# Decay sums of a scan: one f32 pass, or two f32r passes with a split diagonal operand

## The edit

The step sizes are split into a high half in f32r (ScalarE, a Copy) and the rest (VectorE, a subtraction). GpSimd makes one diagonal tile from each half, so four tiles for a group where there were two, and signals each. TensorE runs two f32r passes into each bank, with a copy of `tri_after` in f32r. The diagonal buffer is twice as large; `a` itself is used as before for the other sums.

```diff
@@ -157,9 +157,9 @@
 
         diagD = sb("diagD", [P, CC, P])
         hTb = part("att", 2, 2, KD * AT, split=True)
-        adiag_at = used["att", "workr"]
-        assert adiag_at + 2 * NH * P <= WORK["workr"]
-        adiag = nc.alloc_sbuf_tensor_at("adiag", [P, 2, NH * P], fp32, offset=base + 4 * adiag_at)
+        asplit = part("att", 2, 2, AG * NH, split=True)
+        adiag = part("att", 2, 2, NH * P, split=True)
+        after_r = part("att", P, split=True)
         xn_a = part("att", AG, DM)
         U = part("att", 2, TAPS - 1 + AT)
         hist = sb("hist", [P, CONVC, TAPS - 1])
@@ -224,8 +224,8 @@
             "pool": ("outer", "gul", "col")}
         ATT_SEMS = {
             "pe": ("hps", "pps", "dtps", "cums", "zps", "xps", "cbps", "segps", "ydps", "offps", "stps", "ytps", "ops"),
-            "act": ("h", "hist", "u", "xc", "eu", "decays", "lx", "tz", "xt", "bt", "ss", "yt", "o"),
-            "dve": ("xn", "conv", "raw", "ab", "a", "cbm", "m", "yoff", "yadd", "state", "yg", "x1", "hl"),
+            "act": ("h", "hist", "u", "xc", "eu", "decays", "lx", "tz", "xt", "bt", "ss", "yt", "o", "ahi", "after"),
+            "dve": ("xn", "conv", "raw", "ab", "a", "alo", "cbm", "m", "yoff", "yadd", "state", "yg", "x1", "hl"),
             "pool": ("ad", "xdt", "xdd", "dec")}
         ffn_s = [{n: sem(f"f{L}_{n}") for names in FFN_SEMS.values() for n in names} for L in range(2)]
         att_s = {n: sem(f"a_{n}") for names in ATT_SEMS.values() for n in names}
@@ -770,6 +770,11 @@
                 dve.wait_ge(S["raw"], nth(f + 1))
                 v.scalar_tensor_tensor(ab, raw, -1.0, raw, ALU.mult, ALU.max).then_inc(S["ab"], 1)
 
+            def step_sizes_lo(f, q):
+                dve.wait_ge(S["ahi"], nth(f + 1))
+                v.tensor_tensor(asplit[:, q, LO, :], a[:, q, :, :].rearrange("p g h -> p (g h)"),
+                                asplit[:, q, HI, :].bitcast(fp32), ALU.subtract).then_inc(S["alo"], 1)
+
             def step_sizes(f, q):
 
                 v.tensor_tensor(a[:, q, :, :], dt[:, q, :, :], negA[:, :].unsqueeze(1).to_broadcast([P, AG, NH]), ALU.mult)\
@@ -837,6 +842,7 @@
                         sizes()
                     ch.wait(sizes.last)
                     step_sizes(f, r)
+                    step_sizes_lo(f, r)
                     conv(f, r, 2)
                 gated(k + 1, 1)
                 if front:
@@ -860,6 +866,7 @@
                 sizes()
             ch.wait(sizes.last)
             step_sizes(0, 0)
+            step_sizes_lo(0, 0)
             conv(0, 0, 2)
             last_factors = Steps(factor, FACTOR, "last")
             rest_of_front(0, 0, last_factors)
@@ -1075,6 +1082,10 @@
                 act.wait_ge(S["ab"], nth(f + 1))
                 s.activation(sp[:, 2, :], sp[:, 1, :], ACT.Exp, scale=-1.0).then_inc(S["eu"], 1)
 
+            def sizes_hi(f, q):
+                act.wait_ge(S["a"], nth(f + 1))
+                s.activation(asplit[:, q, HI, :], a[:, q, :, :].rearrange("p g h -> p (g h)"), ACT.Copy).then_inc(S["ahi"], 1)
+
             def chunk_decays(f, q):
                 act.wait_ge(S["cums"], nth(f + 1))
                 s.activation(decays[:, q, :, :, :].rearrange("p w g h -> p (w g h)"), bank[3][:, 0:3 * AG * NH], ACT.Exp)\
@@ -1097,6 +1108,8 @@
                 if front:
                     conv_in(f, r, 2)
                 gated_t(k)
+                if front:
+                    sizes_hi(f, r)
                 output(k, b, 0)
                 if front:
                     rest_of_front(f, r)
@@ -1127,6 +1140,8 @@
             conv_in(0, 0, 1)
             conv_silu(0, 0, 0)
             conv_in(0, 0, 2)
+            sizes_hi(0, 0)
+            s.activation(after_r, tri_after, ACT.Copy).then_inc(S["after"], 1)
             rest_of_front(0, 0)
             next_gate(0, 0, 1)
             conv_silu(0, 0, 4)
@@ -1207,12 +1222,14 @@
 
             def scan_in(b, q):
 
-                pool.wait_ge(S["a"], nth(b + 1))
+                pool.wait_ge(S["alo"], nth(b + 1))
                 for g in range(AG):
                     pool.wait_ge(S["segps"], nth(2 * (b * AG + g - 1)))
-                    gp.tensor_tensor(adiag[:, g, :].rearrange("p (h l) -> p h l", h=NH),
-                                     tri_incl.unsqueeze(1).to_broadcast([P, NH, P]),
-                                     a[:, q, g, :].unsqueeze(2).to_broadcast([P, NH, P]), ALU.mult).then_inc(S["ad"], 1)
+                    for w in (HI, LO):
+                        gp.tensor_tensor(adiag[:, g, w, :].rearrange("p (h l) -> p h l", h=NH),
+                                         tri_incl.unsqueeze(1).to_broadcast([P, NH, P]),
+                                         asplit[:, q, w, NH * g:NH * (g + 1)].bitcast(fp32).unsqueeze(2).to_broadcast([P, NH, P]),
+                                         ALU.mult).then_inc(S["ad"], 1)
 
             def inputs(k, b, q, g):
 
@@ -1444,11 +1461,13 @@
 
             def decay_sums(k, g):
 
-                pe.wait_ge(S["ad"], nth(k))
+                pe.wait_ge(S["ad"], nth(2 * k))
+                pe.wait_ge(S["after"], nth(1))
                 pe.wait_ge(S["yoff"], nth(k - 1))
                 pe.wait_ge(S["state"], nth(k - 1))
                 for n in range(2):
-                    mm(bank[4 + n][:, :], [(tri_after, adiag[:, g, 512 * n:512 * (n + 1)])]).then_inc(S["segps"], 1)
+                    mm(bank[4 + n][:, :], [(after_r, adiag[:, g, w, 512 * n:512 * (n + 1)]) for w in (HI, LO)])\
+                        .then_inc(S["segps"], 1)
 
             def tokens(k, b, q, g):
 
```

## The computation

```python
def segsum(x):
    T = x.shape[-1]
    mask_strict = jnp.tril(jnp.ones((T, T), bool), k=-1)
    mask_incl = jnp.tril(jnp.ones((T, T), bool), k=0)
    xe = jnp.where(mask_strict, x[..., :, None], 0.0)
    xseg = jnp.cumsum(xe, axis=-2)
    return jnp.where(mask_incl, xseg, -jnp.inf)
...
A_cum = jnp.cumsum(Ac, axis=-1)
Lmat = jnp.exp(segsum(Ac))
CB = jnp.einsum('bclhn,bcshn->bhcls', Cc, Bc)
Y_diag = jnp.einsum('bhcls,bcshp->bhclp', CB * Lmat, Xc)
...
dt = jax.nn.softplus(dt + dt_bias)
A = -jnp.exp(A_log)
y = ssd_scan(x * dt[..., None], A * dt, B_ssm, C_ssm, block_len=CHUNK)
```

## The kernel as it stood

| | us |
|---|---|
| time, median of 3 runs | 757.29 (755.0 to 758.22) |
| time of the profiled execution | 755.69 |
| its span | 753.9 |
| PE busy | 667.7 (89%) |
| PEld busy | 538.8 (71%) |
| DVE busy | 575.7 (76%) |
| ACT busy | 324.3 (43%) |
| POOL busy | 292.6 (39%) |
| adiag by POOL, L1213, 16 x 2.04 | 32.3 |

### One profiled run, no edit

The page is one execution under the profiler, slowest core; times in us unless marked ns, Lnnn a source line. Parts: engine busy times, 40 slices in busy tenths (PEclk is TensorE's granted clock), DMA queues, the critical chain, the costliest instruction groups (busy, mean ns, idle before and its releaser), DMA issues.

```text
span 753.9 us, 12064 instructions
## 1 busy us (share of the span) xinstructions
PE 667.7 (89%) x3728; PEld 538.8 (71%) x3728; DVE 575.7 (76%) x1424; ACT 324.3 (43%) x670; POOL 292.6 (39%) x208
## 2 busy tenths in 40 slices
PE   0678999999999689889898989889798999999996
PEld 0566888888888557666675757565687888888886
DVE  4999896795977757687877769675889995876941
ACT  3454423415242545464645465463353524324232
POOL 5255363543634232323324232323025452732632
PEclk9999999999999779999999999998999999999999
DMA  9101000000000000000000000000000000000000
GB/s 340 50 1 64 1 0 1 0 0 0 0 0 1 0 1 1 1 1 1 1 0 0 0 0 0 0 0 0 1 1 0 2 29 0 0 28 0 28 1 29
DMA packets 6273, 11.02 MB, mean 15 GB/s; under 512 B 736, under 2 KB 5088, under 8 KB 5856
## 3 DMA queue, kind: packets, MB, share of 16 engines
q1 hardware_dynamic: 6240, 10.62, 3.9%
HBM read 8.52 MB, written 2.10 MB: 14 GB/s over the span
## 4 chain that ended last, share of the span: by engine, by line
issue 31%; PE 30%; DVE 19%; POOL 14%; ACT 3%; SPq 1%; DVEq 1%; POOLq 0%; ACTq 0%
PE bank L1259 19%; PE bank L1357 7%; POOL workr L1154 6%; PE bank L1265 2%; POOL workr L1158 2%; POOL adiag L1213 2%; DVE work L720 2%; POOL work L1166 2%; POOL work L1221 1%; DVE work L440 1%; DVE rs L395 1%; PE bank L1486 1%; DVE work L558 1%; DVE equal L534 1%; POOL work L1225 1%
## 5 line engine op out<-in xcount | busy, mean ns | idle before, releaser
L1154 POOL TENSOR_TENSOR workr<-work,workr 128x512 fp32r<-128x512 f32 x64 | 89.7, 1401 | 167.2 <-ACT workr L903 167.2
L1259 PE MATMUL bank<-workr,wg 128*128 (+1 forms) x384 | 103.9, 406 | 1.5 <-DVE work L558 1.5
L1357 PEld LDWEIGHTS bank<-wd,workr 128*128 128x128 f32 x768 | 99.4, 191 | 8.0 <-DVE x L599 3.1
L1357 PE MATMUL bank<-wd,workr 128*128 128x256 f32 x768 | 103.3, 284 | 0.5
L903 ACT ACTIVATE workr<-work 128x512 fp32r<-128x512 f32 x64 | 40.4, 631 | 141.1 <-DVE work L558 122.1
L1259 PE MATMUL bank<-workr,wu 128*128 (+1 forms) x384 | 98.5, 392 | 0.0
L720 DVE SCALAR_TENSOR_TENSOR work<-work,small 128x256 f32<-128x256 f32 x120 | 82.2, 685 | 17.8 <-ACT hist L1026 16.3
L1265 PE MATMUL bank<-cst,work 128*128 128x128 f32 (+1 forms) x400 | 64.1, 284 | 35.5 <-DVE work L440 25.2
L1265 PEld LDWEIGHTS bank<-cst,work 128*128 128x128 f32 (+1 forms) x400 | 47.7, 146 | 65.0 <-issue 45.1
L1259 PE MATMUL bank<-workr 128*128 128x256 f32 (+2 forms) x432 | 77.7, 327 | 7.9 <-DVE workr L730 5.9
L1259 PEld LDWEIGHTS bank<-workr,wu 128*128 128x128 f32 x384 | 72.8, 190 | 15.8
(11 more groups left out here) (148 smaller groups left out, 1178.6 us busy)
## 6 DMA issues: line engine op xcount, KB each, us to landing
x<-in_u SPq DMA_DIRECT2D x4, 512.0 KB, 6.8
out<-x SPq DMA_DIRECT2D x4, 512.0 KB, 2.9
work<-in_wu SPq DMA_DIRECT2D x1, 1024.0 KB, 5.9
work<-in_wg SPq DMA_DIRECT2D x1, 1024.0 KB, 7.9
work<-in_wd SPq DMA_DIRECT2D x1, 1024.0 KB, 11.7
work<-in_win SPq DMA_DIRECT2D x1, 640.0 KB, 4.1
work<-in_de SPq DMA_DIRECT2D x1, 512.0 KB, 10.6
work<-in_ue SPq DMA_DIRECT2D x1, 512.0 KB, 11.3
```

Source lines behind the costliest of these rows:

```text
L1154: gp.tensor_tensor(gus[:, LO, n % 2, :], gu[:, n % 2, :], gus[:, HI, n % 2, :].bitcast(fp32), ALU.subtract)\
L1259: last = nc.tensor.matmul(out, lhsT, rhs, start=n == 0, stop=n == len(pairs) - 1)
L1357: last = nc.tensor.matmul(o, lhsT, rhs, start=u % NU == 0 and m == 0 and g % 2 == 0, stop=u == NU - 1 and m == 2, skip_group_check=True)
```

## Expected

TensorE sets the pace over much of a group but waits for VectorE at its end. Eight groups' delay of 2.6 us (+21), about +1.5 for the first diagonal, minus some 9 of matmul saving: about +13, or 770 us, range 757 to 782.

## On the chip

The edit cost 3.3% of the run time.

| | before | after |
|---|---|---|
| time, median | 757.75 us (755.0 to 762.37, 4 runs) | 782.72 us (778.46 to 784.36, 4 runs) |
| ratio, 95% interval | | 1.0333, 1.0295 to 1.0371 |
| span of the profiled execution | 753.9 us | 781.0 us |
| PE, DVE busy | 667.7, 575.7 us | 676.4, 596.7 us |
| ACT, POOL busy | 324.3, 292.6 us | 327.4, 325.1 us |

The change costs 25.0 us.

A forecast was written before the change was run, and what follows sets the result against it.

The forecast's parts named there:

- The direction, the engine and the place: Attention stage, group's end: VectorE's last convolution comes later and TensorE waits for it; slower, chance 0.75.
- 2.6 us a group for the delay of the last convolution: Group's end: two more GpSimd tiles hold back two more VectorE instructions, small steps start tiles later; 8 x 2.6 = +21 us.
- 1.5 for the first diagonal: First diagonal of the attention stage: about +1.5 us, added once to the eight groups' delay.
- minus the part of 12.6 that lands, some 9: Decay sums on TensorE: four f32r passes save 0.79 us a chunk, at most 12.6 for sixteen; some 9 lands.
- that very wait: Group's end: TensorE waits 0.84 us for VectorE's convolutions and ScalarE's last Silu before the next chunk's transposes.
- The small new steps of the split: Behind the step sizes: Copy and subtraction start the tiles some 0.6 us later; VectorE waits for the subtraction.

## Review

### Why the prediction was right in its direction and wrong in its size

Forecast were 770 us (757 to 782) from 757.3; measured were 782.7, just above the range. The direction, the engine and the place were right. In the sum, the gain from the shorter matmuls did not come, and the price of the tiles was somewhat too small.

**Main cause, foreseen.** GpSimd makes four diagonal tiles for a group instead of two, right beside VectorE's convolutions, and VectorE gets about one of its operations on SBUF through for each tile. Making every tile twice in the kernel before, with the products that use them as they were, took 779.7 us against 756.4; making only two in the changed kernel took 762.4 against 782.7. So the tiles cost 20 to 23 us. The forecast had 2.6 us a group for the delay of the last convolution, 0.6 of it for the split steps, so 2.0 us or 16 in all for the tiles, and 1.5 for the first diagonal: 17.5. The delay itself was well sized. The last convolution of a group ended 2.74 us later after the step sizes, 0.46 of it from the split; the product with the gate took 1.67 us instead of 0.69 and one convolution step 2.12 instead of 0.49, while a short gap between the steps went, which leaves 2.3 for the tiles. TensorE's wait behind them grew from 0.84 to 3.38 us. With every tile made twice in the kernel before, a group took 3.4 us more, and 2.3 of these are the delay; the lower clock below is a likely part of the rest. With GpSimd's work kept and the second chunk's tiles moved behind the convolutions, the kernel took 769.3 us, 13.4 less. The Trainium skill, page "GPSIMD Engine Reference", section "Specifications", says that GpSimd shares its SBUF interfaces with VectorE and that they contend, among other cases, when a VectorE instruction has two SBUF inputs; the trace agrees, the operation that reads PSUM passing in 0.67 us beside a running tile.

**The step that failed: "minus the part of 12.6 that lands, some 9".** The 12.6 us are the whole saving of the sixteen chunks' decay sums. The passes themselves were nearly sized right (1.18 us for a chunk against 1.09 forecast, from 1.88), but the forecast let three quarters of the saving land. With the f32r passes alone, two tiles and no split, the kernel took 762.4 us against 757.3, 5.1 more and no gain at all. Three things in its trace stand against the gain. The one of the two decay sums that stands at the group's end is followed by a wait for VectorE, and a shorter matmul there makes the wait longer: it was 10.4 us over six groups against 6.4, where the six sums ahead of it were 4.2 us shorter. The forecast had named that very wait and still counted most of the saving. Then the clock: in the four groups without a turn of VectorE's loop, TensorE's busy time fell by 2.5 us where the passes should have saved 5.6, with granted clocks of 0.90 to 0.95 instead of 0.95. And at the turn of its loop VectorE stood idle for 4.2 and 4.4 us before the first arithmetic, where it was 0.6; the two groups with such a turn took 7.7 us more than before.

**The small new steps of the split, priced at 0.6 us in each group's 2.6.** In the trace VectorE is held 0.46 us in a group, near the forecast. Their effect on the time depends on what else is in the kernel. With the split steps alone (a Copy on ScalarE, a subtraction on VectorE that waits for it) it took 767.9 us against 757.3, 10.6 more: in six groups of its trace 4.8 us are lost in the four without a turn and 4.6 in the two with one, where VectorE stood idle 3.1 us. But added to a kernel that has the f32r passes they cost nothing (762.4 us with and without them), and added to a kernel that has the split steps the passes save 5.5 (767.9 to 762.4). So only the two together have a price, and this is where the forecast went wrong most: it had 8 x 0.6 - 9, or 4 us less, for both, and measured were 5 to 6 us more with two tiles (762.4 against 757.3 or, in the other set of runs, 756.4) and 3 us more with four (782.7 against 779.7, with intervals of the two ratios that overlap). Why the passes and the split don't add up is open. The long wait at the turn is in all three kernels, and no run had the one change or the other without it.

The medians give 5 (from 757.3) for the split and the passes together and 20.3 for the two more tiles, 25.3, against 25.0 measured. The forecast had -4.2 and +17.5, 13.3.

**The clock**, of which the forecast said nothing, is a small part of the loss of the changed kernel. It fell from 0.97 to 0.90 over six groups. With spare matmuls in the long wait it stayed at 0.97, and a group took 36.76 us instead of 37.54, 0.8 of the 3.55 us that a group had lost; the kernel as a whole took 778.4 us instead of 782.7, with intervals of the two ratios that overlap. It counts for more where a small gain is looked for: with two tiles, the passes and the split, a group at a granted clock of 1.00 took 33.47 us and the next one, at 0.90, 35.29, where the two had taken 34.23 and 33.73 before.

### What to carry to other kernels

An engine with 39% busy time isn't free: ask what a longer stretch on it holds up beside it. Here doubling 4 us of GpSimd work for a group put off VectorE's last convolution by 2.3 us and cost the kernel 20 us, and 13 of them came back when half of the tiles were made at another place. Before counting a matmul saving, look at what stands behind that matmul: if the next wait is for another engine, the saving becomes part of the wait. And two small changes measured one by one need not add up: here one cost 5 us, the other 10.6, and both together 5 to 6.

### What the runs showed of the hardware that was not expected

At the turn of its loop VectorE waited 3.1 to 4.4 us before the first arithmetic in the changed kernel and in the kernels with two tiles, with the late tiles, with the filled wait, with f32r alone and with the split alone, and at most 0.6 us in the kernel before and in the one with every tile made twice. Queue 14, which carries instructions, moved 27 packets in each of the six kernels with the wait, and 17 in each of the two without it. In the one with f32r alone two packets fall into such a wait of 4.2 us, and a third lands as it ends. The Trainium skill, page "Runtime: NRT & Kernel Launch", section "Instruction fetch mechanics", says that a taken branch whose target isn't in the window held on the chip makes a fetch by DMA necessary before the engine goes on; the packets in that wait agree with it, though the trace doesn't tell which engine they were for.

The wait isn't due to a longer loop body: with f32r alone VectorE's loop has the same operations as before, and what is new in its program, other than addresses and semaphore numbers, is one semaphore increment ahead of the first layer. That the wait comes from where the body lies in the instruction memory is my reading, and no run shifted the body alone. In that kernel the two groups with a turn took 7.7 us more than before, where the shorter passes of their four chunks could save 2.8.
